# A perceiver block on one core: raw rows in the first projection, and half of the context product moved into attention's first steps

### Which function is being tuned?

```python
# block 1: embeds = layernorm(x), patch_embeds = ctx (64, 257, 512), patch_lens (64, 257)
def rmsnorm(x, g, eps=1e-5):
    var = jnp.mean(jnp.square(x), axis=-1, keepdims=True)
    return x * jax.lax.rsqrt(var + eps) * g

h = jnp.einsum('bld,ed->ble', rmsnorm(layernorm(x), g_res), W_in) + b_in
h_patch = rmsnorm(ctx, g_init)[..., :256]
bidx = jnp.cumsum(patch_lens, axis=1) - 1
boundary = zeros.at[rows, bidx].set(1)             # over the 32 positions of a sequence
plug = jnp.clip(jnp.cumsum(boundary, axis=1) - 1, 0, plen - 1)
s = associative_scan(decaying sum of h_patch)      # constant decay
x = x + s[rows, plug] + h
# block 2: x = x + attention(layernorm(x)), 16 heads of 16, causal, 32 positions
# block 3: x = x + experts(layernorm(x)), 8 experts, each takes its 256 best tokens
```

### Which lines change?

- The first stage turns the raw rows X. The mean is taken out of w_in once (means of its columns by TensorE, subtracted by VectorE), and 1/std is applied to the projection's result, in the operation that adds x. XH is gone, and so is the addition of b_in on GpSimd: b_in is split into three bf16 parts and added by a bf16 product into each tile's context sum.
- Tiles are projected in order 0 to 15. Steps of the patch search are spread over other tiles. The context of tiles 0 to 7 has banks of its own and runs behind the projections of tiles 10 to 15.
- The router's means and columns are computed while tiles 13 to 15 are projected.
- The context of tiles 8 to 15 is added in steps 0, 1 and 2 of attention (3, 3 and 2 tiles), its statistics a step later, and the norms of these tiles are computed in step 3. The roots of its context norms share the chain of attention's norms of tiles 0 to 7.
- Loads are reordered (rows 0 first, then constants and w_in), ScalarE's table is loaded ahead, and in the first three steps the exponentials and the low part of the turned rows have another place.

```diff
-            for q in (2, 3):
-                rows_of(q)
+            rows_of(0)
             sp.dma_start(cf[:, :], a["cf"]).then_inc(s_const, 16)
+            sp.dma_start(cols[:, :], a["cols"]).then_inc(s_cols, 16)
             sp.dma_start(w_in[:, :, :], a["w_in"].rearrange("(c p) e -> p c e", p=P)).then_inc(s_win, 16)
+            for q in range(1, 4):
+                rows_of(q)
...
 # GpSimd
-            for q in (2, 3, 0, 1):
-                pool.wait_ge(s_x[q], 16)
-                with pool.Fori(q * QT, (q + 1) * QT) as n:
-                    nc.gpsimd.tensor_tensor(RES[:, n, 0:D], X[:, n, :], row("b_in"), ALU.add).then_inc(xb_ready, 1)
+            pool.wait_ge(s_rows_in, 16)
+            b_in_rows()
+            pool.wait_ge(s_ctx[0], 16)
+            gains(range(0, H8))
...
+            all_blocks(range(0, H8))
+            gains(range(H8, NT))
             for c in range(DC):
                 pool.wait_ge(wh_ready, c + 1)
                 nc.gpsimd.tensor_tensor(wl_qkv[:, c, 0:3 * D], w_qkv[:, c, :], ...).then_inc(wl_ready, 1)
+            all_blocks(range(H8, NT))
 # ScalarE
+            for n in range(NT):
+                rows_turned(n)
+                if n == H8:
+                    act.wait_ge(g_done, 1)
+                    nc.scalar.activation(G[:, :], bank[6][:, :], ACT.Copy).then_inc(g_ready, 1)
+                if 4 <= n < 12:
+                    for k in range(2):
+                        power_of(2 * (n - 4) + k)
...
+                if n >= H8 + 2:
+                    scaled(n - H8 - 2)
...
             act.wait_ge(norm_a, 1)
             normed(0)
+            for m in range(H8, H8 + 2):
+                scaled(m)
             turned(0)
             normed(1)
+            for m in range(H8 + 2, NT):
+                scaled(m)
...
-                if live(n - 1):
+                if live(n - 1) and not filling(n):
                     exps(n - 1)
                 if live(n + 1):
                     turned(n + 1)
                 if live(n + 2):
                     normed(n + 2)
+                if live(n - 1) and filling(n):
+                    exps(n - 1)
 # VectorE
-                nc.vector.tensor_scalar(XH[:, j, :], X[:, tile, :], mean[:, bass.ds(tile, 1)], rr[:, bass.ds(tile + NT, 1)],
-                                        ALU.subtract, ALU.mult).then_inc(xh_ready, 1)
+            def projected(n):
+                dve.wait_ge(a_done, n + 1)
+                nc.vector.scalar_tensor_tensor(RES[:, n, 0:D], bank[2 + n % 2][:, 0:D], rr[:, NT + n:NT + n + 1], X[:, n, :],
+                                               ALU.mult, ALU.add).then_inc(a_taken, 1)
...
+            dve.wait_ge(mean_done, 1)
+            nc.vector.tensor_tensor(w_in[:, :, :], w_in[:, :, :], bank[3][:, 0:D].unsqueeze(1).broadcast_to([P, DC, D]),
+                                    ALU.subtract).then_inc(w_in_centred, 1)
+            dve.wait_ge(stat_ready, H8)
+            moments(EPS_X, first)
+            rsqrt(slice(NT, NT + H8))
...
+            between = {0: hit, 1: lambda: halve(HALF // 2), 2: lambda: halve(HALF // 4), 3: lambda: (halve(HALF // 8), any_patch()), 5: plugged, 7: picked}
...
+            for n in range(H8, NT):
+                projected(n)
+                if n >= H8 + 3:
+                    depooled(n - H8 - 3, early_banks[(n - H8 - 3) % 2])
+                    moments_of(n - H8 - 3)
+                if n == NT - 2:
+                    router_columns()
...
             dve.wait_ge(stat1_ready, H8)
-            dve.wait_ge(centre_done, 1)
-            norms(EPS_A, first, norm_a)
+            moments(EPS_A, first)
+            context_squares(H8)
+            rsqrt(slice(H8, NT + H8))
+            nc.vector.sem_inc(rsqrt_ctx, 1)
+            shifted(first, norm_a)
...
-                if isinstance(n, int) and n == 0:
+                if filling(n):
+                    turned_rest(n + 1)
+                if isinstance(n, int) and n < 3:
+                    late_context(range(H8 + 3 * n, min(H8 + 3 * n + 3, NT)))
+                if isinstance(n, int) and 1 <= n < 4:
+                    for m in range(H8 + 3 * n - 3, min(H8 + 3 * n, NT)):
+                        moments_of(m)
+                if isinstance(n, int) and n == 3:
                     dve.wait_ge(stat1_ready, NT)
                     norms(EPS_A, second, norm_a)
 # TensorE
+            def depooled(m, to):
+
+                if m == 0:
+                    pe.wait_ge(b_in_ready, 1)
+                nc.tensor.matmul(to[:, 0:D], bf16c("rows_of_three"), b_in_parts[:, :], start=True, stop=False)
                 pe.wait_ge(u_ready, m + 1)
                 pe.wait_ge(gt_ready, m + 1)
+                nc.tensor.matmul(to[:, 0:D], GT[:, m % H8, :], CTX[:, m, 0:D], start=False, stop=True).then_inc(b_done, 1)
...
+            input_means()
+            pe.wait_ge(w_in_centred, 1)
+            between = {4: join, 6: spread, 8: depool, 13: router_means}
+            for n in range(NT):
+                project(n)
+                if n + 2 < NT:
+                    turn(n + 2)
+                if n in between:
+                    between[n]()
+                if n >= H8 + 2:
+                    early_context(n - H8 - 2)
...
             def step(n, j):
                 if live(n):
                     qkv(n)
                 if live(n + 1):
                     turned(n + 1)
+                if isinstance(n, int) and n < 3:
+                    late_context(range(H8 + 3 * n, min(H8 + 3 * n + 3, NT)))
```

More of the change, by code:

```diff
@@ L263, in perceiver @@
         rsqrt_ctx = sem("rsqrt_ctx")
-        h_taken = sem("h_taken")
+        a_taken = sem("a_taken")
+        b_taken = sem("b_taken")
+        a_done = sem("a_done")
+        b_done = sem("b_done")
+        average_ready = sem("average_ready")
+        mean_done = sem("mean_done")
+        w_in_centred = sem("w_in_centred")
+        b_in_step = sem("b_in_step")
+        b_in_ready = sem("b_in_ready")
+        s_cols = sem("s_cols")
+        ones_ready = sem("ones_ready")
         s_win = sem("s_win")
@@ L393, in perceiver, with ctx_at @@
         H8 = NT // 2
-        LATE = 4
-        late_banks = [bank[b] for b in (1, 6, 4, 5)]
+        LATE = 3
+        late_banks = [bank[b] for b in (1, 5, 6)]
+        early_banks = [bank[b] for b in (4, 5)]
+        def ctx_at(m):
+            return m
         block = ctx.enter_context(nc.Block())
@@ L410, in live, with filling @@
             return not isinstance(t, int) or 0 <= t < NT
+        def filling(n):
+            return isinstance(n, int) and n < 3
         def indices_of(e):
@@ L428, in rows_of @@
                 sp.dma_start(X[:, q * QT:(q + 1) * QT, :], x_dram[:, q * QT:(q + 1) * QT, :]).then_inc(s_x[q], 16)
-            for q in (2, 3):
-                rows_of(q)
[L432 to L436, removed]
-                rows_of(q)
+            rows_of(0)
+            sp.dma_start(cf[:, :], a["cf"]).then_inc(s_const, 16)
+            sp.dma_start(cols[:, :], a["cols"]).then_inc(s_cols, 16)
+            sp.dma_start(w_in[:, :, :], a["w_in"].rearrange("(c p) e -> p c e", p=P)).then_inc(s_win, 16)
+            for q in range(1, 4):
+                rows_of(q)
+            sp.dma_start(rows[:, first_rows], a["rows"][first_rows].partition_broadcast(P)).then_inc(s_rows_in, 16)
             for q in range(4):
@@ L497, in blocks, with b_in_rows, gains, all_blocks @@
                                         f32c("own").rearrange("p (b s) -> p b s", b=BT), ALU.mult).then_inc(gt_ready, 1)
-            pool.wait_ge(power_ready, H8)
-            with pool.Fori(0, H8) as n:
-                gain(n)
+            def b_in_rows():
+                b = row("b_in")
+                mid, low = slice(2 * S, P), slice(3 * S, P)
+                nc.gpsimd.tensor_copy(b_in_parts[:, :], b).then_inc(b_in_step, 1)
+                pool.wait_ge(b_in_step, 1)
+                nc.gpsimd.tensor_tensor(b_in_left[:, :], b, b_in_parts[:, :], ALU.subtract).then_inc(b_in_step, 1)
+                pool.wait_ge(b_in_step, 2)
+                nc.gpsimd.tensor_copy(b_in_parts[mid, :], b_in_left[mid, :]).then_inc(b_in_step, 1)
+                pool.wait_ge(b_in_step, 3)
+                nc.gpsimd.tensor_tensor(b_in_left[low, :], b_in_left[low, :], b_in_parts[low, :], ALU.subtract).then_inc(b_in_step, 1)
+                pool.wait_ge(b_in_step, 4)
+                nc.gpsimd.tensor_copy(b_in_parts[low, :], b_in_left[low, :]).then_inc(b_in_ready, 1)
+                pool.wait_ge(b_in_ready, 1)
+            def gains(tiles):
+                for m in tiles:
+                    if m % QT == 0:
+                        pool.wait_ge(power_ready, m + QT)
+                    gain(m)
+            def all_blocks(tiles):
+                for m in tiles:
+                    if m >= H8:
+                        pool.wait_ge(b_done, m - H8 + 1)
+                    blocks(m, m % H8)
+            pool.wait_ge(s_rows_in, 16)
+            b_in_rows()
+            pool.wait_ge(s_ctx[0], 16)
```

(143 more changed lines are left out.)

114 lines of the change are left out of this document (40 added, 74 removed).

### What did one profiled run look like?

How to read it: one execution, slowest core, us unless ns; L and a number is a source line. 1 busy time by engine, 2 the same in 40 slices (tenths; PEclk the granted TensorE clock), 3 DMA queues, 4 the chain that set the end, 5 groups by cost and what they waited for, 6 DMA issues and landing times.

```text
span 370.4 us, 8928 instructions
## 1 busy us (share of the span) xinstructions
PE 268.8 (73%) x3025; PEld 226.4 (61%) x3041; DVE 257.6 (70%) x688; ACT 189.6 (51%) x395; POOL 217.2 (59%) x199
## 2 busy tenths in 40 slices
PE   0557697657989899898640112599999998999891
PEld 0334465446767677676420000599999897999891
DVE  4997557947889989898748777654757748674530
ACT  0476435116686877867524000346847556584650
POOL 6996349334354554634007950334989898988753
PEclk9988699968999999999955555559999999999996
DMA  8990000630001010110117230104272756726222
GB/s 241 363 385 30 1 1 2 218 124 2 30 30 57 28 57 28 51 36 32 58 57 227 58 113 0 30 28 143 30 257 35 252 108 192 256 40 200 28 30 28
DMA packets 24922, 35.98 MB, mean 97 GB/s; under 512 B 2113, under 2 KB 19521, under 8 KB 24769
## 3 DMA queue, kind: packets, MB, share of 16 engines
q1 hardware_dynamic: 21824, 31.45, 24.9%
q0 software_dynamic: 3072, 4.20, 6.6%
HBM read 29.35 MB, written 6.29 MB: 96 GB/s over the span
## 4 chain that ended last, share of the span: by engine, by line
PE 55%; DVE 21%; issue 12%; POOL 5%; DMA 2%; ACT 1%; DVEq 1%; SPq 0%; ACTq 0%; POOLq 0%
PE bank L1553 10%; PE bank L1393 10%; PE bank L1545 7%; PE bank L1427 5%; PE bank L1404 5%; PE bank L1418 5%; DVE CTX L1141 4%; PE bank L1319 4%; PE bank L1500 3%; DVE CTX L1267 2%; POOL W2l L594 2%; POOL out L624 2%; DMA X<-in_x 2%; PE bank L1327 1%; PE bank L1310 1%
## 5 line engine op out<-in xcount | busy, mean ns | idle before, releaser
L550 POOL TENSOR_TENSOR X<-X,cf 128x512 f32<-128x512 f32 x16 | 16.6, 1039 | 55.9 <-DVE X L1024 45.5
L594 POOL TENSOR_TENSOR W2l<-V,W2h 128x1024 fp32r<-128x1024 f32 x16 | 42.1, 2632 | 1.0 <-ACT W2h L787 1.0
L732 ACT ACTIVATE Ebd<-X 32x512 f32<-32x512 f32 x64 | 40.0, 624 | 3.9 <-DVE X L1049 3.3
L624 POOL DMA_INDIRECT out<-CTX,IDX x16 | 32.8, 2051 | 13.3 <-DVE CTX L1267 11.2
L1545 PE MATMUL bank<-XETf,CTX 128*128 128x256 f32 x128 | 39.9, 394 | 0.0
L1545 PE MATMUL bank<-rounded,W1h 128*128 128x256 f32 x128 | 38.8, 385 | 0.0
L1553 PE MATMUL bank<-W2h,rounded 128*128 128x256 f32 x128 | 37.1, 290 | 1.8 <-POOL W2l L594 1.0
L1553 PE MATMUL bank<-W2l,rounded 128*128 128x256 f32 x128 | 36.0, 282 | 0.0
L1553 PE MATMUL bank<-W2h,HMl 128*128 128x256 f32 x128 | 36.0, 281 | 0.0
L1393 PE MATMUL bank<-rounded,XTh 128*128 128x512 f32 (+1 forms) x128 | 31.0, 366 | 4.4 <-ACT XTh L705 2.8
L1253 DVE TENSOR_TENSOR HMl<-bank,rounded 128x512 fp32r<-128x512 f32 x32 | 22.0, 690 | 17.1 <-ACT rounded L798 16.4
(11 more groups left out here) (209 smaller groups left out, 794.9 us busy)
## 6 DMA issues: line engine op xcount, KB each, us to landing
CTX<-in_w SPq DMA_DIRECT2D x16, 512.0 KB, 6.7
V<-in_w SPq DMA_DIRECT2D x8, 1024.0 KB, 5.6
CTX<-in_ctx SPq DMA_DIRECT2D x4, 1024.0 KB, 12.5
X<-in_x SPq DMA_DIRECT2D x4, 512.0 KB, 7.2
out<-RES SPq DMA_DIRECT2D x16, 128.0 KB, 1.7
x<-RES SPq DMA_DIRECT2D x16, 128.0 KB, 1.8
CTX<-in_b SPq DMA_DIRECT2D x1, 1024.0 KB, 8.8
V<-in_w_qkv SPq DMA_DIRECT2D x1, 768.0 KB, 13.3
```

The lines of the kernel that those rows point to most:

```text
L594: nc.gpsimd.tensor_tensor(W2l[:, f, :], W2[:, j, f, :], W2h[:, f, :].bitcast(F32), ALU.subtract).then_inc(w2l_ready, 1)
L624: nc.gpsimd.indirect_dma_start(out[:, :], bass.IndirectOffsetOnAxis(ap=IDX[:, e, h:h + 1], axis=0), Y[:, j, h, :], None, compute_op=ALU.ad ...
L732: last = nc.scalar.activation(Ebd[own, :, b, :], ST[own, :, :], ACT.Copy)
```

### How long did it take before?

| what | value |
|---|---|
| time, median of 3 runs | 372.51 us (371.69 to 372.84) |
| the profiled execution | 372.3 us, span 370.4 us |
| TensorE matmul busy | 268.8 us (73%) |
| VectorE busy | 257.6 us (70%) |
| ScalarE busy | 189.6 us (51%) |
| GpSimd busy | 217.2 us (59%) |
| mean granted TensorE clock | 0.872 |
| chain that ended last | PE 55%, DVE 21%, issue 12%, POOL 5% |

### What was expected?

The prediction took a serial path, no one engine, to bound the kernel around the change. Its terms, -8 - 4 + 3.5 + 3.5 = -5, gave a forecast of 367.5 us, range 362.5 to 371.5.

### What happened to the run time?

Run time went down by 1.5%.

The kernel went from 372.1 us (4 runs, 371.67 to 372.84) to 366.38 us (4 runs, 365.65 to 367.77): a ratio of 0.9849, 95% interval 0.9813 to 0.9885, so 5.7 us less. The profiled execution took 365.65 us, span 363.8 us, 6.6 us under the span before; mean granted clock 0.871.

A forecast was written before the change was run, and what follows sets the result against it.

The forecast's parts named there:

- First half, forecast 4 us earlier: First eight tiles: about 4.4 us of row operations leave VectorE's path, statistics are folded, so the second half starts 4 us earlier.
- the norms end near 58: Second half of tiles, ahead of attention: the attention norms end near 58 instead of 63.1 us.
- all engines would be balanced there: Second half of tiles: all engines then have 13 to 15 us of work.
- the router columns would be hidden: Second half of tiles: router columns, 1.8 us (63.3 to 65.1), are hidden.
- Late work out of the way of the first projection, 8 us: Before attention: late additions and statistics, 2.64 and 2.62 us, leave the way; first queries near 63, about 8 us earlier.
- the norms chain out of step 0, 4 us: Attention step 0: the second norms chain (71.5 to 75.5 us) leaves it, a gain of 4 us.
- What comes back, 3.5 and 3.5 us: Attention: late context products in the first three steps lose 3.5 of 6.8 us; norms chain in step 3 costs 3.5.
- Forecast 12 won and 7 given back: Whole change: gains of 8 and 4 us against 3.5 and 3.5 us back, sum -5.
- The strongest case against the forecast: Attention steps 0 to 4: additions, statistics and norms chain cost 14 us against 12 won, giving 374.5; slower has chance 0.12.

### Why was the prediction right in its sum and wrong in its terms?

**The cause.** The time fell by 5.7 us. (Step n of attention is the one that takes tile n's queries, keys and values.) The rebuilt first stage together with the new order of operations in attention's first steps gave about 9.5 us, and spreading the late tiles over these steps took 3.8 us of it back. With the late context, its statistics and its norms put back ahead of attention and into step 0, and all else as changed, the kernel took 362.6 us on the scale on which the changed one takes 366.4 and the one before 372.1. The traces agree in kind and are smaller in size: at the start of routing that kernel is 8.7 us ahead of the one before (188.23 against 196.97 us), and the changed one is 2.15 us behind it (190.38). The other 1.2 us of its shorter span lie in routing and experts, which no edit touched, and stay unexplained.

**First half, forecast 4 us earlier: too small.** The prediction counted that the second half of tiles would start some 4 us sooner, from eight row operations (4.4 us) and a statistics chain that is folded into another (2.2 us). In the trace VectorE's first operation behind the roots of the second half came at 32.2 us, against 40.1 us before: 7.9 us. The folding gave almost nothing: from the second half's statistics to this operation it took 3.8 us, against 4.1 before. The row operations were sized somewhat high: eight of them put back cost 3.1 us in time. Missed was what GpSimd's additions of b_in did to VectorE. The prediction named their 14.0 us and priced them at nothing. With eight of sixteen put back, the first halving of the patch search took 1.73 us instead of 1.23, and the stretch up to the second half's statistics grew by 1.55 us; the kernel's time rose by 1.9 us, with overlapping intervals. The kernel before had the same signs, the first three of these beside its sixteen additions (11.86 to 25.88 us), the fourth beside the context gains that GpSimd computed next:

```profile
17.34 1.67 DVE V L931
...
19.79 0.62 DVE XH L917
...
22.28 0.72 DVE XH L917
...
26.60 0.72 DVE nhits_h L935
```

An XH row took 0.41 us where GpSimd was idle, and nhits_h took 0.21 us after the change. The Trainium skill, "SBUF — State Buffer", section "Who interferes with whom", states that a VectorE instruction with two SBUF inputs contends with a GpSimd instruction that reads SBUF, and that `tensor_reduce` never does. The trace agrees in part: beside the eight additions the two-input halving grew from 1.23 to 1.73 us and the reduction took 0.69 us in both kernels, but the next halving, also with two inputs, stayed at 0.71 us.

A third part is read from the trace and not tested. Before, the last row operation of the first half (31.88 us) had still to be turned and projected, and VectorE sat idle for 2.4 us until it could take the result at 35.04 us. Raw rows need no such operation before they are turned, and this wait is gone. How the whole 7.9 us divide was not taken apart further.

**Second half, "the norms end near 58": 55.3.** It was forecast that all engines would be balanced there and that the router columns would be hidden. They weren't: they stand on the chain at 44.67 to 47.15 us, and TensorE sat idle 2.5 us behind them. From the second half's start to the first norms chain it took 19.3 us, against 19.8 before. So nearly the whole lead of 8.0 us at the norms was won in the first half.

**Late work out of the way of the first projection, 8 us, and the norms chain out of step 0, 4 us: right in the sum, but the 4 us were put down to the wrong step.** Queries came 9.3 us earlier and tile 1's products ended 12.8 us earlier, against 12 forecast. But the chain did not have to leave step 0 for this. With the late work put back in front and this chain back in step 0, the first queries came only 4.9 us earlier than before, and the low part of tile 1's turned rows (XTl), for which TensorE waits, 8.4 us earlier: 67.12 us against 75.51. The change also puts XTl of the next tile ahead of late additions, statistics and norms on VectorE in steps 0 to 2, so there the chain ran behind XTl. It then stood ahead of tile 1's queries, and even these were taken 7.8 us earlier than before (70.92 against 78.68), 2.9 us more than the lead at the first queries. The first 8 us came differently too: the norms were 8.0 us early instead of about 5, but from there to the first queries only 1.3 us more were won instead of 3, with tile 0's products, 4.26 us at half the clock, on the way.

**What comes back, 3.5 and 3.5 us.** Late context: with its products and additions cut to 8 columns, the kernel was 3.4 us faster, but its trace places only some 1.4 us of that, so 3.5 us is neither shown nor refuted. The prediction priced a late product with its bias product at 0.85 us; at full clock they took 0.54 us after the change (one every 0.54 us from 66.13 us on). The norms chain in step 3 was sized too small: without it the kernel was 5.5 us faster. It costs more than its own 3.5 us on VectorE, since it stands in VectorE's order ahead of XTl of tile 4: TensorE's third pass for tile 4 had to wait until 91.47 us. The new order, XTl first, ends with step 2, one step before the chain. Whether XTl ahead of the chain in step 3 would save this, as it did in step 0, was not run. The two removals give 8.9 us, while the lead in the trace shrinks by 6.2 to 6.5; they must not be added.

**The sum.** Forecast 12 won and 7 given back; the traces show 12.8 and 6.2. The range and the direction held, by terms that erred both ways: the first half gave 4 us more than counted, and the lead was won in other places than forecast. These terms did not ask what the kernel would do with the late work left in front. The strongest case against the forecast, that additions and the norms chain in the filling steps (0 to 2, while the pipeline fills) and behind them cost more than the move wins, was true in its direction: against the late work in front, the move wins 4.4 us at the first queries, is 3.5 us ahead at tile 3, and is 2.15 us behind at tile 5. Its size, 14 us, was not. The time did not turn slower, because the rest of the change had given more than was counted.

**Clock.** Not forecast: TensorE sat idle 4.5 us ahead of tile 0, the granted clock of 50 to 56 us was 0.50 (1.2 of 2.4 GHz), and tile 0's products took 4.26 us against about 2.2 us for tile 1's, which ran at 0.99 and more. Before, late context products ran ahead of tile 0's, at full clock. The Trainium skill, "TensorE: Matmul & The Clock Gate", Part 1, states that the default state is throttled and that activity releases it; the rows agree, 0.50 in the idle stretch and 1.00 there when TensorE was given 14 more products. With those, tile 0's products took 3.77 us and the kernel 2.0 us less, with overlapping intervals; in two kernels without them tile 0's took 3.82 and 3.88 us. So what the low clock costs the changed kernel stays open. With the late work put back in front, it has a price in the trace: the first four late products with their bias products took 1.07 us each at 0.50, the last four 0.54 us, and VectorE's additions waited for them. By estimate from these rows, that is 2.1 us ahead of that kernel's first queries.

### What carries over to other kernels?

A change of two parts needs each part's value: here the sum was forecast within a microsecond, while one part won 9.5 us and the other lost 3.8. Before moving work into "idle" steps of a pipeline, look at the engine that takes it and at what stands behind it in that engine's order. A norms chain of 3.5 us held TensorE up where it stood ahead of an operation that TensorE waited for (before, and in step 3 after), and cost less where it stood behind that operation. And work of GpSimd that never ends a wait can still have a price, to be read in the durations of VectorE's operations beside it.

### What did the hardware show?

- A VectorE maximum of two halves, 128 x 2048 bf16, took 1.23 us alone and 1.73 us beside GpSimd additions of 128 x 256; one of 128 x 1024 took 0.71 us either way. A 128 x 32 operation with two inputs went from 0.21 to 0.68 us; a reduction stayed at 0.69 us, and an operation of one PSUM and one SBUF tensor at 0.48 us.
- A VectorE operation of 128 x 256 f32 with one tensor input (XH) took 0.41 us where GpSimd was idle and 0.61 to 0.86 us beside its additions or multiplications of 128 x 256.
- After products that ended at 53.8 us, and a wait, the granted clock was still 1.00 at 54 to 56 us and 0.50 at 58 to 60 us, with TensorE busy for 0.4 us from 55.4 us and again from 56.5 us on.
